# Gathers issued 14 duos in front of their scores, weights loaded a phase earlier, and the bias split, statistics and output scatters moved

### What does this kernel compute?

```python
x = layer0(x, adj)      # transformer layer over the graph
x = gat(x, adj)         # graph attention layer
x = layer2(x, adj); x = layer3(x, adj)

def transformer(x, adj, ...):
    q, k, v = split(layer_norm(x, g1, be1) @ w_qkv)       # 8 heads of 32
    scores = where(adj != 0, q k^T * SCALE, -inf)         # about 9 neighbours of 3327 nodes
    x = x + softmax(scores) v @ w_proj + b_proj
    h2 = layer_norm(x, g2, be2)
    return x + gelu(h2 @ w1 + b1) @ w2 + b2               # 256 -> 1024 -> 256

def gat(x, adj, ...):
    h = x @ Wt.T + bt                                     # 256 -> 64
    s = leaky_relu(h @ Wa.T + ba, 0.2)
    w = softmax(where(adj > 0, s, -9e15), axis=1)
    y = x + (w @ h) @ Wp.T + bp
    return gamma * normalised(y) + beta
```

### What was edited?

Five parts. Gathers are placed 14 duos in front of their scores in GpSimd's program instead of 5, still not before the ring's slot is free. The two halves of the mean and variance, and their merging, are run at once and no longer spread between scores. The weights of layers 0 and 1 are loaded in the first phase and in the graph attention layer; layer 2 loads its own as before. In all three layers VectorE's split of the bias rows stands behind the first softmax instead of ahead of the first score, and SyncE moves the parts at the same step. The scatters of the output in layer 2 stand behind the last gather. The keys of the dense attention path, which these inputs do not take, have their own buffer.

```diff
--- before.py
+++ after.py
@@ -27,7 +27,7 @@
 SLOTS = (24, 14, 13, 12, 11, 11, 10, 10, 10, 9, 9, 9, 8, 8, 8, 8, 7, 7, 7, 6, 6, 6, 5, 5, 4, 4)
 PAIR_ORDER = (12, 11, 10, 9, 8, 7, 0, 6, 5, 4, 3, 2, 1)
 RING = 22
-AHEAD = 5
+AHEAD = 14
 
 
 class Steps:
@@ -343,6 +343,14 @@
             d = layers_d[L]
             sync.dma_start(cols[:, cg1:], d["cols"][:, cg1:]).then_inc(S["w_qkv"], 16)
             sync.dma_start(w_qkv[:], d["w_qkv"].rearrange("(k p) n -> p k n", p=P)).then_inc(S["w_qkv"], 16)
+
+        def load_weights(sync, L):
+            d = layers_d[L]
+            sync.dma_start(w_proj[:], d["w_proj"].rearrange("(k p) n -> p k n", p=P)).then_inc(S["w_main"], 16)
+            sync.dma_start(cols[:, 0:cg1], d["cols"][:, 0:cg1]).then_inc(S["w_main"], 16)
+            sync.dma_start(rows[:], d["rows"]).then_inc(S["w_main"], 16)
+            sync.dma_start(w_1, d["w1"].rearrange("(k p) n -> p k n", p=P)).then_inc(S["w_main"], 16)
+            sync.dma_start(w_2, d["w2"].rearrange("(k p) n -> p k n", p=P)).then_inc(S["w_main"], 16)
 
 
 
@@ -420,6 +428,7 @@
                         sync.dma_start(adjT_d[t], at_st[:, t % 3, :]).then_inc(S[f"adjT_moved_{t % 3}"], 16)
                     for stage, g in plan.get(t, []):
                         qkv_sync(sync, "first", 0, stage, g, 0)
+                load_weights(sync, 0)
                 sync.wait_ge(S["scattered"], 16 * T)
                 sync.dma_start(rec_at[:, 0:PAIRS, :], lists_d[0:PAIRS * P, :].rearrange("(t p) c -> p t c", p=P)).then_inc(S["reloaded_0"], 16)
                 sync.wait_ge(S["reloaded_0"], 16)
@@ -427,6 +436,7 @@
                 sync.wait_ge(S["diagonal"], 16)
                 sync.wait_ge(S["xq_stored"], 16 * T)
                 sync.wait_ge(S["w_qkv"], 32)
+                sync.wait_ge(S["w_main"], 16 * 5)
                 sync.wait_ge(S["x_landed_0"], 16 * 2)
                 sync.wait_ge(S["x_landed_1"], 16 * (PAIRS - 2))
                 for b in range(3):
@@ -706,7 +716,7 @@
                         block.scalar(idle)
             with ExitStack() as ph:
                 mask = sbuf("dense_mask", [P, NP], I32, ph)
-                kT = w_ff[:, 0:NP]
+                kT = sbuf("dense_keys_transposed", [P, NP], F32, ph)
                 vg = sbuf("dense_values", [P, T, P], F32, ph)
                 st = sbuf("dense_row_statistics", [P, 4], F32, ph)
                 qp = sbuf("dense_q_tile", [P, P], F32, ph)
@@ -914,7 +924,9 @@
 
                 entries = [(10 * g + o, stage, g) for g in range(PAIRS) for o, stage in mlp + [(lag + o, stage) for o, stage in after]]
                 entries.sort(key=lambda e: e[0])
-                plan = schedule(phase, [(step_at(g, tick - 10 * g), stage, g) for tick, stage, g in entries])
+                last_gather = max(gather_at)
+                plan = schedule(phase, [(max(step_at(g, tick - 10 * g), last_gather + 1 if stage == "store" else 0), stage, g)
+                                        for tick, stage, g in entries])
                 END = max(plan) + 1
 
                 def own_landed(engine, t):
@@ -963,27 +975,23 @@
                             if j == 0:
                                 load_own(t)
                     landed(sync, 0, 1)
-                    d = layers_d[L]
-                    sync.dma_start(w_proj[:], d["w_proj"].rearrange("(k p) n -> p k n", p=P)).then_inc(S["w_main"], 16)
-                    sync.dma_start(cols[:, 0:cg1], d["cols"][:, 0:cg1]).then_inc(S["w_main"], 16)
-                    sync.dma_start(rows[:], d["rows"]).then_inc(S["w_main"], 16)
-                    sync.dma_start(w_1, d["w1"].rearrange("(k p) n -> p k n", p=P)).then_inc(S["w_main"], 16)
-                    sync.dma_start(w_2, d["w2"].rearrange("(k p) n -> p k n", p=P)).then_inc(S["w_main"], 16)
+                    if L == 2:
+                        load_weights(sync, L)
                     if L == 1:
                         load_qkv_weights(sync, 2)
                     if L == 0:
                         sync.dma_start(g_wt[:], gat_d["wt"].rearrange("(k p) n -> p k n", p=P)).then_inc(S["w_gat"], 16)
                         sync.dma_start(g_wp[:], gat_d["wp"]).then_inc(S["w_gat"], 16)
                         sync.dma_start(g_rows[:], gat_d["rows"]).then_inc(S["w_gat"], 16)
-                    weights_landed(sync)
-                    sync.wait_ge(S["bias_parts"], L + 1)
-                    for k, part in enumerate((bias_hi, bias_mid, bias_lo)):
-                        for i in range(2):
-                            sync.dma_start(bias_3[k:k + 1, :, i * D:(i + 1) * D], part[0:1, :, :]).then_inc(S["bias_moved"], 16)
                     for u in range(END):
                         for t, j in gather_at.get(u, []):
                             if L == 2 and j == 0:
                                 load_own(t)
+                        if u == step_of["softmax", 0, 0]:
+                            sync.wait_ge(S["bias_parts"], L + 1)
+                            for k, part in enumerate((bias_hi, bias_mid, bias_lo)):
+                                for i in range(2):
+                                    sync.dma_start(bias_3[k:k + 1, :, i * D:(i + 1) * D], part[0:1, :, :]).then_inc(S["bias_moved"], 16)
                         if L == 1:
                             for stage, g in plan.get(u, []):
                                 if stage == "store_own":
@@ -1145,6 +1153,16 @@
                     bg = Chains()
                     chain_of, inverse_at = {}, {}
 
+                    def bias_parts():
+                        weights_landed(dve)
+                        dve.tensor_copy(bias_hi[:], rows[:]).then_inc(vec.sem, vec.one())
+                        dve.wait_ge(vec.sem, vec.n)
+                        dve.tensor_tensor(bias_rest[:], rows[:], bias_hi[:], ALU.subtract).then_inc(vec.sem, vec.one())
+                        dve.wait_ge(vec.sem, vec.n)
+                        dve.tensor_copy(bias_mid[:], bias_rest[:]).then_inc(vec.sem, vec.one())
+                        dve.wait_ge(vec.sem, vec.n)
+                        dve.tensor_tensor(bias_lo[:], bias_rest[:], bias_mid[:], ALU.subtract).then_inc(S["bias_parts"], 1)
+
                     def scores_of(t, j):
                         k, n = first_duo[t] + j, width(t, j)
                         landed(dve, t, j)
@@ -1241,12 +1259,10 @@
                                 dve.wait_ge(S["x_copied"], T0 + 2 * g + 2)
                             dve.tensor_tensor(xp, ps_w[:, 0, :].rearrange("p (i n) -> p i n", i=2), xp, ALU.add).then_inc(S["w0_free"], 1)
                             dve.wait_ge(S["w0_free"], k_out)
-                            chain_of["normalise", g] = bg.start(statistics(dve, xp))
+                            bg.complete(bg.start(statistics(dve, xp)))
                         elif stage == "normalise":
-                            bg.complete(chain_of[stage, g])
                             normalise(dve, xp, xn_use(phase, "turn", g))
                         elif stage == "qkv_normalise":
-                            bg.complete(chain_of[stage, g])
                             normalise(dve, xp, xn_use(phase, "qkv_turn", g), of=1)
                         elif stage == "residual":
                             dve.wait_ge(S["down"], 4 * (G0 + g) + 4)
@@ -1256,21 +1272,13 @@
                             dve.tensor_tensor(x2, ps_o[:, 1, :].rearrange("p (i n) -> p i n", i=2), xp, ALU.add).then_inc(S["o1_free"], 1)
                         elif stage == "qkv_norm":
                             x2_ready(dve, g)
-                            chain_of["qkv_normalise", g] = bg.start(statistics(dve, xp, of=1))
+                            bg.complete(bg.start(statistics(dve, xp, of=1)))
                         elif stage[:8] == "gat_tile":
                             t = 2 * g + int(stage[8])
                             dve.wait_ge(S["o0_full"], uses.no("o0", phase, stage, g))
                             dve.wait_ge(S["w_gat"], 48)
                             dve.tensor_tensor(xh_st[:, b, t % 2, D:], ps_o[:, 0, 0:GH], g_rows[:, 0:GH], ALU.add).then_inc(S["o0_free"], 1)
 
-                    weights_landed(dve)
-                    dve.tensor_copy(bias_hi[:], rows[:]).then_inc(vec.sem, vec.one())
-                    dve.wait_ge(vec.sem, vec.n)
-                    dve.tensor_tensor(bias_rest[:], rows[:], bias_hi[:], ALU.subtract).then_inc(vec.sem, vec.one())
-                    dve.wait_ge(vec.sem, vec.n)
-                    dve.tensor_copy(bias_mid[:], bias_rest[:]).then_inc(vec.sem, vec.one())
-                    dve.wait_ge(vec.sem, vec.n)
-                    dve.tensor_tensor(bias_lo[:], bias_rest[:], bias_mid[:], ALU.subtract).then_inc(S["bias_parts"], 1)
                     held = []
                     for u in range(END):
                         if u < len(steps):
@@ -1284,6 +1292,8 @@
                                 sums_of(*held.pop(0))
                             if kind == "softmax":
```

(4 more changed lines are left out.)

### What does the profiler show before the change?

How to read it: one execution, slowest core, us unless ns; L and a number is a source line. 1 busy time by engine, 2 the same in 40 slices (tenths; PEclk the granted TensorE clock), 3 DMA queues, 4 the chain that set the end, 5 groups by cost and what they waited for, 6 DMA issues and landing times. The chain is left out here.

```text
span 1997.0 us, 21691 instructions
## 1 busy us (share of the span) xinstructions
PE 1433.0 (72%) x6500; PEld 1064.0 (53%) x6500; DVE 1375.2 (69%) x3617; ACT 601.4 (30%) x1081; POOL 1005.3 (50%) x1167
## 2 busy tenths in 40 slices
PE   3777204988788873999248887889881498778886
PEld 2544102766566662776126665666650276556765
DVE  5979309887988741766098878887611888798880
ACT  3655100433242311233104332343320043123421
POOL 1000445777676601344557667667215467766741
PEclk9989655899898996999659988999895598889888
DMA  9998155666665504343646667666216466665630
GB/s 360 372 377 320 48 186 156 203 182 181 192 193 167 174 7 131 121 168 136 243 153 205 199 184 221 192 194 211 80 53 213 146 193 181 175 192 174 196 91 11
DMA packets 126560, 358.48 MB, mean 180 GB/s; under 512 B 29076, under 2 KB 46744, under 8 KB 123096
## 3 DMA queue, kind: packets, MB, share of 16 engines
q0 software_dynamic: 68336, 223.81, 37.2%
q1 hardware_dynamic: 52872, 129.48, 18.0%
q10 hardware_dynamic: 5216, 3.58, 0.6%
HBM read 293.40 MB, written 63.39 MB: 179 GB/s over the span
## 5 line engine op out<-in xcount | busy, mean ns | idle before, releaser
L1306 POOL DMA_INDIRECT gathered_edges<-node_rows,neighbour_rows x693 | 703.7, 1015 | 214.4 <-issue 198.1
L1026 PE MATMUL ps_a<-gathered_edges,identity_f 128*128 128x256 f32 x882 | 321.8, 480 | 372.2 <-DVE gathered_edges L1192 273.9
L1026 PEld LDWEIGHTS ps_a<-gathered_edges,identity_f 128*128 128x128 f32 x882 | 177.7, 228 | 469.2 <-DVE gathered_edges L1192 291.3
L1060 PE MATMUL ps_w<-ff_input_transposed,w_and_w 128*128 128x256 f32 x1248 | 309.4, 405 | 8.6 <-ACT ff_input_transposed L287 8.6
L1072 PE MATMUL ps_o<-w_and_w,ff_hidden 128*128 128x256 f32 x1248 | 292.8, 387 | 0.0
L1060 PEld LDWEIGHTS ps_w<-ff_input_transposed,w_and_w 128*128 128x128 f32 x1248 | 256.2, 207 | 50.9 <-ACT ff_input_transposed L287 11.3
L1154 DVE TENSOR_TENSOR query_times_key<-gathered_edges 128x512 f32<-128x512 f32 (+1 forms) x441 | 269.7, 615 | 17.1 <-DMA gathered_edges<-node_rows,neighbour_rows 7.4
L1160 DVE TENSOR_REDUCE edge_scores<-query_times_key 128x16 f32<-128x512 f32 (+1 forms) x441 | 267.9, 609 | 2.5
L1192 DVE TENSOR_TENSOR gathered_edges<-gathered_edges,ps_q 128x512 f32<-128x512 f32 (+1 forms) x441 | 267.0, 606 | 3.4 <-ACT ps_q L1102 2.6
L1072 PEld LDWEIGHTS ps_o<-w_and_w,ff_hidden 128*128 128x128 f32 x1248 | 237.5, 193 | 40.5 <-issue 9.0
L263 POOL TENSOR_SCALAR reciprocal_deviation<-mean_and_variance 128x2 f32<-128x2 f32 x91 | 25.3, 278 | 462.7 <-DVE mean_and_variance L237 462.1
(11 more groups left out here) (169 smaller groups left out, 1859.2 us busy)
## 6 DMA issues: line engine op xcount, KB each, us to landing
adj_by_target<-adj_by_target_tile SPq DMA_DIRECT2D x26, 1664.0 KB, 13.6
node_rows<-kvq_to_store SPq DMA_DIRECT2D x52, 384.0 KB, 2.5
gathered_edges<-node_rows,neighbour_rows POOLq DMA_INDIRECT x693, 3.8
adj_transposed<-adj_transposed_tile SPq DMA_DIRECT2D x26, 416.0 KB, 13.2
adj_transposed_in<-adj_transposed SPq DMA_DIRECT2D x26, 416.0 KB, 3.2
own_rows_by_place<-kvq_to_store SPq DMA_DIRECT2D x26, 384.0 KB, 2.7
gathered_edges<-own_rows_by_place SPq DMA_DIRECT2D x26, 384.0 KB, 4.4
node_rows<-x_nodes SPq DMA_DIRECT2D x52, 128.0 KB, 2.7
```

The source lines that it names most:

```text
L1026: pe.matmul(ps_a[:, 0:D], identf[:], ring[:, k % RING, 0, D:2 * D], start=(j == 0), stop=(j == duos[t] - 1)).then_inc(S["spread"], 1)
L1060: m = pe.matmul(ps_w[:, c % 2, j * 2 * P:(j + 1) * 2 * P], w_1[:, k, f * P:(f + 1) * P], h2T[:, k, :], start=(k == 0), stop=(k == KD - 1))
L1306: pool.indirect_dma_start(ring[:, k % RING, i, :], None, halves_d[table], bass.IndirectOffsetOnAxis(ap=nbr_row[:, t, c:c + 1], axis=0)).th ...
```

### How long did it take before?

| what | us |
|---|---|
| median of 3 runs | 1994.13 (1991.82 to 1997.74) |
| the profiled execution | 1998.74 |
| its span | 1997.0 |
| TensorE busy | 1433.0 (72%) |
| VectorE busy | 1375.2 (69%) |
| GpSimd busy | 1005.3 (50%) |
| ScalarE busy | 601.4 (30%) |

### What did the forecast say?

VectorE and TensorE were taken to set the pace in turns. Layer starts summed to 43 us net of the graph attention loss, plus 5 for deeper gathers, less 3 for statistics: about 45 us gained, 1949 us, range 1922 to 1974.

### Faster or slower?

Change in run time: +1.2%.

| what | before | after |
|---|---|---|
| median, us | 1992.97 (1989.06 to 1997.74, 4 runs) | 2018.6 (2016.2 to 2023.34, 4 runs) |
| span of the profiled execution, us | 1997.0 | 2014.5 |
| TensorE / VectorE busy, us | 1433.0 / 1375.2 | 1423.0 / 1384.9 |

The changed kernel is slower: ratio 1.0123, 95% interval 1.01 to 1.0146. A gain of 45 us was forecast and a loss of 25.6 us came.

A forecast was written before the change was run, and what follows sets the result against it.

The forecast's parts named there:

- the deeper gather order is worth little: GpSimd's gathers: the ring already stays filled, so issuing them further ahead gains only about 5 us.
- The adverse case: Last layer: some 20 scatters ahead of the next variances, deeper gathers delaying every normalisation 1 us: 2005 us; slower 0.04.
- The starts of the three transformer layers: Layer starts: scores begin with the first rows, winning about 20 us in the first layer, 16 in each other.
- The weights put in front of the node rows in the graph attention layer: Layer 1's 2.5 MB of weights delay the graph attention layer's start: 7 to 10 us lost.
- The statistics in one go: VectorE's mean and variance run at once expose a few short drains, some 3 us lost.

### Why was the prediction wrong?

**The main cause.** The deeper gather order (gathers 14 duos of neighbours ahead of their scores, not 5) makes the kernel slower, because GpSimd runs one program in order and the short computation of the reciprocal deviation, which VectorE needs to normalise a pair, sits in that program behind the gathers. At depth 14 the first deviation of layers 0 and 1 stands behind 59 gathers instead of 44. They take GpSimd 1.3 us each whether or not anybody needs them yet. VectorE stood 23.45 us for it in layer 0 and 15.68 us in layer 1; in layer 0 TensorE and ScalarE did nothing meanwhile. About 7.3 of the 23.45 us is a gap on GpSimd that is there at depth 5 as well. With the depth alone put back to 5, the two waits were 4.59 us and nothing, a third one near the end went from 17.48 to 6.67, and the kernel took 1978.38 us instead of 2018.6 (ratio to the kernel before 0.9894 instead of 1.0123).

**The step that failed: "the deeper gather order is worth little", taken as a gain of 5 us.** It cost 40.2 us by the medians, some 46 by the ratios. It was read from the wrong wait. The sum took GpSimd's 462.1 us of waiting for variances as proof that GpSimd has time to spare, and VectorE's mere 17.1 us in front of the scores as proof that nothing more than a small gain was at stake. Both are true of the kernel before. But GpSimd built its lead at the start of each layer while VectorE waited for the weights (36 to 43 us each), and so reached the first deviation in time, with 16.2 us to spare in layer 0 and 16.4 in layer 1. The other part of the change took exactly that wait away. So the price of the depth depends on the rest: with only the depth raised, the kernel before took 5.9 us more (ratio 1.0035, interval 1.0014 to 1.0057), and VectorE waited 7.29 us for the first deviation of layer 0 and 1.14 for that of layer 1. By these waits most of the difference is the early start; a part, the 17.48 us near the end, comes with the grouped scatters. The forecast added up terms that were not independent.

**The adverse case was named and mis-sized.** The prediction said that deeper gathers could delay every normalisation by 1 us and that some 20 output scatters behind the last gather could hold up the variances, for 2005 us. The delay isn't spread: it falls on the first pair of layers 0 and 1, where the lead has to be issued. When the first pair's deviation was spared the longer queue, the wait came at the second pair (14.29 and 13.62 us) and the kernel still took 2013.7 us. The chance of 0.04 was far too small for a case whose quantities, 15 gathers at 1.25 us in front of one instruction, could be counted from the schedule.

**The scatters.** Eighteen scatters of the output, put behind the last gather, stood in a row in front of the deviation of the eleventh pair of the last layer and held VectorE for 17.48 us. With them at their old steps the wait was gone and the kernel took 2010.61 us, 8.0 us less (12 by the ratios, 1.0063 and 1.0123). With the gathers 5 ahead the wait was 6.67 us, because the row began before the variance was ready, and the two placements of the scatters could not be told apart (1978.38 and 1978.68 us).

**What was right.** The starts of the three transformer layers, where scores no longer wait for weights, were forecast to win 20, 16 and 16 us and won 17.4, 16.0 and 8.5 in the trace. In the last one VectorE still waited 8.63 us for that layer's own weights at the bias split, about what is missing; no run tested it alone. The weights put in front of the node rows in the graph attention layer cost 8.9 us, forecast at 7 to 10. The start gains less that cost make 33.0 us. With the gathers 5 ahead and the scatters at their old steps, the end of the last pair was 13.4 us ahead, and the time 15.5 us below that of the kernel before. So a good part of what the starts win is lost on the way as well; no run tells by what. In layer 0 of that run the lead over the kernel before shrank from 15.4 us at the first pair to 11.0 at the second and 4.0 at the last. VectorE waited 4.86 us for the first deviation there, less than GpSimd's gap of 7.42 us in front of it.

**The statistics in one go** (the halves of a mean and variance no longer spread between scores) were put at 3 us of loss. With them spread again the kernel took 2022.33 us, 3.7 more, within the scatter of the runs (ratios 1.0119 and 1.0123): no loss is seen.

### What carries over to other kernels?

When an engine that issues transfers also has a small computation on the critical path, count the instructions in front of that computation in its program and multiply by its time per issue; here prefetch depth was paid there, and not in the DMA. A long wait of that engine in the old trace is slack only for as long as the engine it waits for stays late, so a change that starts that other engine earlier has to be summed together with one that lengthens the queue. The Trainium skill (Perfetto Trace Analysis, DMA Optimizations) says that balancing DMAs over the engines that can issue them may help where descriptor generation is the bottleneck. No run here moved a gather to another engine. Nor was the small computation moved off GpSimd, which would take it out of the queue altogether. Of the ways to shorten the queue only the shallower order and the scatters at their old steps were measured.

### What did the runs show of the hardware?

GpSimd issued indirect gathers (128 rows of 2 KB) back to back at 1.30 us each over 59 of them, though each took 3.8 us (median) to land, and indirect scatters of the output at 1.28 us each over 18.

In layer 0, and only there, the first computing instruction on GpSimd after the opening run of gathers started 7.3 to 8.0 us after the last gather ended, though the variance had long been there (7.34 us in the changed kernel, 7.98 with the gathers 5 ahead, 7.41 in the kernel before with gathers 14 ahead, 7.57 with the first pair spared). In the kernel before, a wait of 16.2 us for the variance stands in that place, so whether it has the gap can't be seen. In layer 1 the same instruction followed the last of 59 gathers within 0.1 us. Gaps with no releaser also stand in front of the first gather of each layer: 7.43 us in layer 0, 14.69 in layer 1 and 7.41 in layer 2 of the changed kernel. The profile names nothing for any of them ("issue"), and no run separates their cause.
